# Constants and low-rank factors first, and Wr and Wo loaded later in the prefix

### What does this kernel compute?

```python
# x: (4, 4096, 1024); ln = layernorm without weights; dec = sigmoid(decay)
h = ln(x)
r, k, v = sigmoid(h @ Wr.T), h @ Wk.T, h @ Wv.T
scale = exp(t * log(dec))
state = cumsum(k * v / clip(scale, 1e-10), axis=time) * scale
x = x + rmsnorm(r * state, ln_w) @ Wo.T
low = up_aux @ (lora_up @ (lora_down @ down_aux))
x = x + ln(x) @ W.T + b + ln(x) @ low.T
```

### Which lines change?

The constants are put at the head of SyncE's queue; ScalarE takes the first exponential from them behind its third normalisation, the logarithm one chunk later, and VectorE takes more chunks' statistics before it waits for either. The four low-rank factors are loaded right behind Wk and Wv. Wr is loaded from prefix step 6 to step 13 (chunk c = 14 to 21), one tile in each; Wo from step 7 to step 14, and scaled one step after its load. Before, both went one tile in two steps from chunk 8.

```diff
--- before.py
+++ after.py
@@ -241,10 +241,10 @@
                 e.dma_start(out=x_tile(c)[:], in_=x_pre[c * 128:(c + 1) * 128, :]
                             ).then_inc(x_sem(c)[0], 16)
 
+            e.dma_start(out=cst[:], in_=cst_h).then_inc(d_cst, 16)
             x_load(0)
             e.dma_start(out=ident[:], in_=id_h).then_inc(d_id, 16)
             x_load(2)
-            e.dma_start(out=cst[:], in_=cst_h).then_inc(d_cst, 16)
             x_load(4)
             x_load(6)
             for c in range(8, 11):
@@ -502,7 +502,7 @@
 
             e.memset(kc_[:, 0:1], LN_CAP).then_inc(v_kc, 1)
             e.memset(kc_[:, 2:3], -0.5).then_inc(v_kc, 1)
-            for c in range(4):
+            for c in range(5):
                 stats(c)
 
             e.wait_ge(a_pro, 1)
@@ -514,8 +514,8 @@
             for b in range(4):
                 e.tensor_scalar_add(tb[:, b:b + 1], cst[:, 17:18], 512.0 * b
                                     ).then_inc(v_pro, 1)
-            stats(4)
-            stats(5)
+            for c in range(5, 8):
+                stats(c)
             e.wait_ge(a_pro, 2)
             e.tensor_scalar_mul(nld[:], lnd[:], -1.0).then_inc(v_pro, 1)
             e.tensor_scalar_mul(bpre[:, 0:8], lnd[:], 2047.0).then_inc(v_pro, 1)
@@ -525,8 +525,6 @@
                 e.tensor_scalar(bown[:, 8 * b:8 * b + 8], lnd[:], tb[:, b:b + 1],
                                 LN_CAP, ALU.mult, ALU.add).then_inc(v_pro, 1)
 
-            for c in range(6, 8):
-                stats(c)
             for n in range(NP):
                 m = n % 8
                 e.wait_ge(p_k, n + 1)
@@ -746,14 +744,15 @@
             e.wait_ge(v_kc, 1)
             e.activation(out=kc_[:, 1:2], in_=kc_[:, 0:1], func=AF.Exp
                          )
-            e.wait_ge(d_cst, 16)
-            e.activation(out=e8[:], in_=cst[:, 0:8], func=AF.Exp, scale=-1.0
-                         ).then_inc(a_pro, 1)
             normalise(0)
             for c in range(1, 8):
                 normalise(c)
                 evacuate(c - 1)
-                if c == 4:
+                if c == 2:
+                    e.wait_ge(d_cst, 16)
+                    e.activation(out=e8[:], in_=cst[:, 0:8], func=AF.Exp, scale=-1.0
+                                 ).then_inc(a_pro, 1)
+                if c == 5:
                     e.wait_ge(v_pro, 3)
                     e.activation(out=lnd[:], in_=dec[:], func=AF.Ln
                                  ).then_inc(a_pro, 1)
@@ -853,15 +852,21 @@
                 e.dma_start(out=wo_stage[kc % 2][:], in_=Wo_h[kc]
                             ).then_inc(d_wo[kc % 2], 16)
 
+            e.dma_start(out=ldT[:], in_=ldT_h).then_inc(d_lora, 16)
+            e.dma_start(out=luT[:], in_=luT_h).then_inc(d_lora, 16)
+            e.dma_start(out=da, in_=da_h).then_inc(d_lora, 16)
+            e.dma_start(out=uaT, in_=uaT_h).then_inc(d_lora, 16)
+
 
             e.wait_ge(a_ap, 8)
             for c in range(8, 24):
                 rsqrt_first(c)
-                kc = (c - 8) // 2
-                if c % 2 == 0:
-                    wo_load(kc)
-                else:
-                    weights(WR, Wr_h, kc, d_wr)
+                if 14 <= c < 22:
+                    weights(WR, Wr_h, c - 14, d_wr)
+                if 15 <= c < 23:
+                    wo_load(c - 15)
+                if c >= 16:
+                    kc = c - 16
                     e.wait_ge(d_wo[kc % 2], 16 * (kc // 2 + 1))
                     if kc == 0:
                         e.wait_ge(d_cst, 16)
@@ -870,10 +875,6 @@
                                     ALU.mult).then_inc(g_wo, 1)
             wf_load(0)
             wf_load(1)
-            e.dma_start(out=ldT[:], in_=ldT_h).then_inc(d_lora, 16)
-            e.dma_start(out=luT[:], in_=luT_h).then_inc(d_lora, 16)
-            e.dma_start(out=da, in_=da_h).then_inc(d_lora, 16)
-            e.dma_start(out=uaT, in_=uaT_h).then_inc(d_lora, 16)
             e.dma_start(out=bb[:], in_=b_h.broadcast_to((128, D))).then_inc(d_bb, 16)
 
             wf_load(2)
```

### What does the profiler show before the change?

The page is one execution under the profiler, slowest core; times in us unless marked ns, Lnnn a source line. Parts: engine busy times, 40 slices in busy tenths (PEclk is TensorE's granted clock), DMA queues, the critical chain, the costliest instruction groups (busy, mean ns, idle before and its releaser), DMA issues.

```text
span 495.9 us, 6542 instructions; the slowest of 8 cores (486.0 to 495.9 us)
## 1 busy us (share of the span) xinstructions
PE 418.6 (84%) x2036; PEld 193.3 (39%) x2036; DVE 305.1 (62%) x524; ACT 131.0 (26%) x142; POOL 104.3 (21%) x170
## 2 busy tenths in 40 slices
PE   0178999419999659877999999999999999998954
PEld 0155444104444223232444444444444444443421
DVE  2443855306555727666888778676767767766762
ACT  1456434302443401232333222132122222102210
POOL 3344427121444601011022102010100100101210
PEclk9999999859999959898999999999999999999997
DMA  8989999984666840436463244123123123213423
GB/s 212 242 145 192 145 169 209 145 117 106 171 154 146 224 157 23 127 106 172 97 146 76 64 127 94 61 82 106 44 63 107 43 65 106 78 52 106 149 79 135
DMA packets 58050, 60.03 MB, mean 121 GB/s; under 512 B 44426, under 2 KB 44426, under 8 KB 58016
## 3 DMA queue, kind: packets, MB, share of 16 engines
q1 hardware_dynamic: 48144, 30.99, 26.8%
q0 software_dynamic: 6272, 15.52, 16.9%
q10 hardware_dynamic: 3600, 13.11, 8.6%
HBM read 47.32 MB, written 8.39 MB: 112 GB/s over the span
## 4 chain that ended last, share of the span: by engine, by line
PE 71%; DMA 10%; DVE 6%; issue 4%; ACT 4%; POOL 3%; SPq 1%; ACTq 0%; DVEq 0%; POOLq 0%
PE PS L310 49%; PE PS L420 9%; PE PS L439 9%; DMA lnT<-lnc 3%; DMA cst_t<-cst 3%; ACT lnc L699 2%; PE PS L302 1%; DMA yT<-uaT 1%; DMA ln2T<-lnc 1%; PE PS L403 1%; DVE X L600 1%; ACT lnT L705 1%; ACT lnc L739 1%; DVE WF L563 1%; PE PS L294 1%
## 5 line engine op out<-in xcount | busy, mean ns | idle before, releaser
L310 PE MATMUL PS<-lnT,WK 128*128 128x512 bf16 x496 | 118.8, 388 | 17.4 <-DMA lnT<-lnc 17.4
L310 PE MATMUL PS<-lnT,WV 128*128 128x512 bf16 x496 | 115.8, 381 | 0.0
L310 PEld LDWEIGHTS PS<-lnT,WK 128*128 128x128 bf16 x496 | 48.5, 99 | 80.2 <-issue 25.9
L310 PEld LDWEIGHTS PS<-lnT,WV 128*128 128x128 bf16 x496 | 48.8, 99 | 59.6 <-issue 2.3
L310 PE MATMUL PS<-lnT,WR 128*128 128x512 bf16 x256 | 63.0, 390 | 9.3 <-ACT TH L731 9.3
L439 PE MATMUL PS<-WF,ln2T 128*128 128x512 bf16 x256 | 59.6, 387 | 9.0 <-DMA ln2T<-lnc 8.8
L699 ACT ACTIVATE lnc<-XT,nb,rs 128x1024 bf16<-128x1024 f32 x27 | 33.3, 1238 | 124.7 <-POOL nb L805 124.7
L420 PE MATMUL PS<-WO,yT 128*128 128x512 bf16 x256 | 57.9, 379 | 0.0
L538 DVE SCALAR_TENSOR_TENSOR KP<-ET,cE,PS 128x1024 f32<-128x1024 f32 x16 | 20.5, 1280 | 55.1 <-PE PS L310 45.9
L739 ACT ACTIVATE lnc<-X,nb,rs 128x1024 bf16<-128x1024 f32 x16 | 19.9, 1241 | 96.3 <-POOL nb L820 96.3
L644 DVE TENSOR_TENSOR_SCAN STA<-dec,carry,KP 128x512 f32<-128x512 f32 x32 | 41.1, 1284 | 5.9 <-DVE KP L637 5.9
(11 more groups left out here) (80 smaller groups left out, 343.7 us busy)
## 6 DMA issues: line engine op xcount, KB each, us to landing
XT<-x_own ACTq DMA_DIRECT2D x16, 512.0 KB, 4.7
XR<-x_own SPq DMA_DIRECT2D x16, 512.0 KB, 3.6
out<-X SPq DMA_DIRECT2D x16, 512.0 KB, 2.9
X<-WfT POOLq DMA_DIRECT2D x8, 512.0 KB, 4.7
XT<-x_pre ACTq DMA_DIRECT2D x6, 512.0 KB, 9.1
XT<-x_pre SPq DMA_DIRECT2D x5, 512.0 KB, 8.7
WK<-WkT POOLq DMA_DIRECT2D x8, 256.0 KB, 9.6
WV<-WvT POOLq DMA_DIRECT2D x8, 256.0 KB, 11.0
```

Of the source, the lines that this page charges most:

```text
L310: ins = e.matmul(psum, W[:, m * 1024 + kc * 128: m * 1024 + (kc + 1) * 128], lnT[:, o:o + 512], start=(kc == 0), stop=(kc == 7))
```

### How fast was the old version?

| what | before |
|---|---|
| median of 3 runs | 496.61 us (495.8 to 497.78) |
| the profiled execution | 497.65 us, span of its slowest core 495.9 us (cores 486.0 to 495.9) |
| TensorE busy | 418.6 us, 84% of the span |
| VectorE, ScalarE, GpSimd busy | 62%, 26%, 21% of the span |
| DMA share and rate, 120 to 160 us | 0.73, 170 to 175 GB/s |
| granted clock, share of full: 60 to 80, 80 to 100, 100 to 120 us | 1.00, 0.89, 0.68 |
| granted clock, share of full: 160 to 180, 180 to 200 us | 0.86, 0.89 |

### What did the forecast say?

TensorE was taken to bound the kernel through most of its length, standing at three transfers before the first complete own block. Gains of 4, 6 and 9 us, less about 2 us, made 17 us: 479.5 us, range 470 to 490.

### What happened to the run time?

Faster: a run takes 2.5% less time than it did.

The changed kernel takes 484.88 us (median of 4 runs) against 496.21 us. The ratio is 0.9751, 95% interval 0.9707 to 0.9796, which is 12.4 us of 496.21. The forecast was 479.5 us, 17 us less. From here on, runs in which the cores of one die stood at a lower clock are left out (one of the four behind 484.88 us is such a run, so the two medians lie 11.3 us apart and not 12.4), and the ratios also leave out runs over 1.5% above the same kernel's fastest.

A forecast was written before the change was run, and what follows sets the result against it.

The forecast's parts named there:

- Opening: Kernel start: constants at their queue's head, used behind the third normalisation, could win 8.5 us; 4 us counted.
- Block 2: Third prefix block's 17.4 us wait for a turned chunk: fewer transfers beside the turns; 6 of possible 10.9 us counted.
- Low-rank wait: First low-rank product's 8.9 us wait for its factors: loaded behind Wk and Wv they are there early; 9 us counted.
- Thirteen instead of eight weight loads in steps 8 to 15: Prefix steps 8 to 15: the additional weight loads cost about 2 us.
- The feared other side: Prefix steps: GpSimd waits for Wo, TensorE stalls; 3 us more in seven steps gives about 501 us; slower, chance 0.04.

### Why the direction was right and the sum too large

The main cause of the gain is the early load of the four low-rank factors. GpSimd used to issue them behind all its work for the prefix and two Wf loads, 0.5 us after TensorE had come to them (core 4), and TensorE waited 11.2 us for them (median core, 8.9 to 11.8 on the eight). With these four loads put back and all else changed, the ratio was 1.0014: no gain is left. With these four alone moved, to prefix step 10, two of three runs gave 0.974, the change's own 0.9751, and the third had one late core. The median core, which a late core does not move, says it most clearly: 489.2 to 493.6 us before, 477.4 to 479.0 us after the change, 477.1 to 478.2 us with the four loads alone in step 10, and 476.7 to 482.3 us with them alone right behind Wk and Wv. Whether it would do to put them just ahead of the two Wf loads, no run shows. What was forecast term by term:

- **Opening, forecast 4 us: measured 0.3 us.** The first normalisation did come forward, from 18.71 to 14.32 us (core 4). The step that failed was that the constants could be taken to the head of their queue at no cost. There they delay the first chunks: chunk 2's statistics began at 18.96 us, and at 15.00 us with the constants back in fourth place, all else as changed. ScalarE normalises chunk 2 before it evacuates chunk 1, so the first half projection waited for chunk 2 and began at 24.46 us, as before the change (24.61), and at 20.50 us with the constants back. That kernel took 481.19 us against 484.88, and its first full step began at 42.2 us instead of 44.8 (medians of the cores). So most of the 4 us was there, from the later use of the constants and the statistics taken ahead of it. The Trainium skill, "DMA: Bandwidth & Descriptors", section "Specifications", puts the smallest transfer at full rate at 512 bytes; a row of the constants has 96 bytes. The trace shows the delay behind this small load, 2.5 us for chunk 0 and 4 us for chunk 2; no run changed the row length, so that it is the reason is not shown.
- **Block 2 (the wait ahead of the third prefix block), forecast 6 us: measured -1.6 us.** The step that failed was the reading of a wait of 17.4 us from the profiled core as the wait of the stage. Seven of eight cores of that execution waited 7.0 to 8.0 us, and the last turn (the DMA transpose of a chunk) ahead of it landed there in 6.1 to 7.1 us. The change moved the second Wr load and the first Wo load beside the last turn (on core 4 issued at 91.99 and 92.61 us, the turn at 93.35; before, one Wr load stood there, issued at 90.81, the turn at 92.18), and the median wait rose from 7.3 to 8.95 us. With Wr and Wo alone moved it rose to 8.9 us, so the rise is theirs; that kernel's ratio was 1.0025 (0.9995 to 1.0056).
- **Low-rank wait, forecast 9 us: measured 11.2 us and 3.6 us behind it.** The mechanism was right and the term too small. The wait was again read from the odd core (8.88 us), which came late to it. The 3.6 us, from the product to the first sum of squares, is clock by the trace: on core 0 TensorE's waits in that stage were 9.2 us before and after, while its matmuls, the same ones, were busy for 61.2 us before and 57.1 us after, at a mean granted clock of 0.88 and 0.92. The forecast had named that clock and put almost nothing on it. Directly behind the wait (core 4) the granted clock was 0.80 over 10 us before, and 1.00 after the change; how much of the 3.6 us is due to the wait's end there, and how much to later dips of the clock, was not taken apart.
- **Thirteen instead of eight weight loads in steps 8 to 15, forecast a loss of 2 us: measured about none.** The DMA share rose to 0.87 and 1.00 (120 to 140 and 140 to 160 us, core 4), yet TensorE was busy for all 20 us of both stretches, and from the start of block 2 to the low-rank product's place it took 60.8 us before and 60.7 us after (medians of the cores).
- **The feared other side, GpSimd held by the transfer of Wo in each step and TensorE with it:** it did not come. GpSimd waited 1.0 us for Wo in all between 100 and 160 us on core 4.

The forecast sum was 4 + 6 + 9 - 2 = 17 us; the stages measured 0.3 - 1.6 + 11.2 + 3.6 = 13.5 us, and the times 12.4 us. That the sum came so near is in part luck: of 10 us counted for the opening and block 2 nothing came, and 5.8 us too little on the low-rank wait and a feared loss of 2 us that did not come made up for most of it.

What stays open is the single late core. With the factors alone moved right behind Wk and Wv, the slowest core was 5 to 21 us behind the median one in all eight runs, and the ratio was only 0.9873, with the three slowest of them left out; in the profiled run three cores waited 11 to 23 us ahead of block 2. With Wr and Wo moved later as well, no profiled core waited over 10 us there, the slowest core was 1.6 to 7.9 us behind the median one in four runs, and the ratio was 0.9808. With the factors in step 10 and Wr and Wo left, one of three runs had a late core. So at the change's place for the factors the later Wr and Wo do serve a purpose; at a later place two of three runs did without. Why one core jams and its neighbour does not, no run here shows.

### What carries over to other kernels?

Read a wait on all cores before it goes into a sum: the slowest core is chosen for being odd, and a wait that only it has is neither the stage's price nor the change's gain. Small loads that a matmul needs soon belong ahead of the large loads that it needs later; but at the very head of a queue even a small load delays what follows, so put it where nothing close behind it is urgent. And let the consumer, not the load, move first: taking the constants later in ScalarE's order, with their load left where it was, brought the first full step from 45.1 to 42.2 us.

### What did the runs show of the hardware that was not expected?

- A load of 128 rows of 24 numbers (12 KB) took 16.1 us in fourth place of its queue and 4.6 us at the head (core 4), and at the head it delayed the 512 KB chunk behind it by 2.5 us and the next such chunk by 4 us.
- With the four factor loads alone moved, the same DMA transposes in the same execution landed in 6.5 us on one core (median) and in 18.8 us on its neighbour.
